# Two running sums a chunk, one joint addition for two units, the multiplication of y on VectorE

### What is the reference?

```python
k = (x @ Wk + bk).reshape(Bv, Tv, N_HEAD, LATENT)
v = (x @ Wv + bv).reshape(Bv, Tv, N_HEAD, LATENT)
qc = jnp.einsum('bthd,dl->bthl', q, Wc)
att = jnp.einsum('bthl,bshl->bhts', qc, k) * SCALE
att = jnp.where(causal[None, None], att, -jnp.inf)
att = jax.nn.softmax(att, axis=-1)
y = jnp.einsum('bhts,bshl->bthl', att, v).reshape(Bv, Tv, N_HEAD * LATENT)
return y @ Wo + bo
```

### What was edited?

Each chunk has two sums, one of its even and one of its odd units, in one tile of 128 x 2 x 2 x 512; there are two such tiles in place of four of half the size, and chunks take them in turn. In chunks 1 to 3 the first four units are taken by two additions, unit 0 with unit 2 and unit 1 with unit 3, without a copy; from there to the diagonal one addition of 128 x 2048 adds two units. On the diagonal each unit is added alone. `denominators` is called once a chunk, for two sums of two heads, so four times a pair; its result is copied and sent each time, and VectorE adds the two parts ahead of the reciprocal. VectorE multiplies y, in two halves at units 23 and 26. Cut to its core:

```diff
-    GROUPS = NCH // 2
+    DEN_AFTER = (8, 14, 26)
+    SCALE_AT = (LAST[2], LAST[2] + 3)
...
-        probs = [place(f"probs{i}", [P, 2, CH], fp32, probs_bytes + i * 4 * 2 * CH) for i in range(NP_BUF)]
+        probs_all = place("probs", [P, NP_BUF, 2, CH], fp32, probs_bytes)
+        probs = [probs_all[:, i] for i in range(NP_BUF)]
+        probs_two = [probs_all[:, 2 * i:2 * i + 2] for i in range(NP_BUF // 2)]
         acc_bytes = region("acc_bytes", NCH * 4 * 2 * CH)
-        acc = [place(f"acc{i}", [P, 2, CH], fp32, acc_bytes + i * 4 * 2 * CH) for i in range(NCH)]
-        den_bytes = region("den_bytes", 4 * GROUPS * CH)
-        den = place("den", [P, GROUPS, CH], fp32, den_bytes)
+        acc = [place(f"acc{i}", [P, 2, 2, CH], fp32, acc_bytes + i * 4 * 4 * CH) for i in range(2)]
+        den_bytes = region("den_bytes", 4 * 2 * CH)
+        den = place("den", [P, 2, CH], fp32, den_bytes)
         w_q_low = place("w_q_low", [P, KT, C], f32r, den_bytes)
         w_kc_low = place("w_kc_low", [P, KT, C], f32r, den_bytes + 4 * KT * C)
-        den_c, rden_c = sb("den_c", [P, 2 * T // P]), sb("rden_c", [P, 2 * T // P])
+        den_c, den_both = sb("den_c", [P, 4, T // P]), sb("den_both", [P, 2, T // P])
+        rden_c = sb("rden_c", [P, 2, T // P])
...
+            def send_den(n, c):
+                sp.wait_ge(den_copied, n * NCH + (c + 2 + 1))
+                sp.dma_start(den_scratch[:, c, :], den[0:P:32, c % 2, :]).then_inc(den_sent[c % 2], 16)
+
             def reciprocals(n):
 
-                for g in range(GROUPS):
-                    sp.wait_ge(den_copied, n * GROUPS + (2 + g + 1))
-                    sp.dma_start(den_scratch[g], den[0:P:32, g, :]).then_inc(den_sent, 16)
-                sp.wait_ge(den_sent, n * (16 * GROUPS) + (16 * GROUPS + 48))
-                spread = "g r (a c) -> (g r a) c"
-                sp.dma_start(den_c[:], den_scratch.rearrange(spread, c=2 * T // P)).then_inc(den_back, 16)
+                send_den(n, NCH - 1)
+                for i in range(2):
+                    wait_alone(sp, den_sent[i], n * (8 * NCH) + (8 * NCH + 16))
+                spread = "r c (a k) -> (c a) r k"
+                sp.dma_start(den_c[:], den_scratch.rearrange(spread, k=T // P)).then_inc(den_back, 16)
                 sp.wait_ge(rden_made, n + 1)
-                sp.dma_start(rden_scratch.rearrange(spread, c=2 * T // P), rden_c[:]).then_inc(rden_sent, 16)
-                sp.wait_ge(rden_sent, n * 16 + 16)
-                sp.wait_ge(y_scaled, n + 1)
+                sp.dma_start(rden_scratch.rearrange(spread, k=T // P), rden_c[:]).then_inc(rden_sent, 16)
+                wait_alone(sp, rden_sent, n * 16 + 16)
+                wait_alone(sp, y_scaled, n * 2 + 2)
                 for h in range(2):
-                    src = rden_scratch.rearrange("g (c h) n -> h (g c) n", h=2)[h:h + 1]
                     sp.dma_start(rden[h * LAT:(h + 1) * LAT, :, :],
-                                 src.to_broadcast([LAT, NCH, CH])).then_inc(rden_back, 16)
...
+                        for c in range(NCH - 1):
+                            send_den(n, c)
...
-            def denominators(n, g):
-                last_unit = LAST[2 * g + 1]
-                pe.wait_ge(summed, n * NU + (last_unit + NP_BUF + 1))
-                pe.wait_ge(den_copied, n * GROUPS + (g + 1))
+            def denominators(n, c):
+                pe.wait_ge(summed, n * NU + (LAST[c] + NP_BUF + 1))
+                pe.wait_ge(den_copied, n * NCH + (c + 1))
                 for r in range(4):
-                    last = mm(pd[32 * r:32 * (r + 1), g, :], ones[:], acc[2 * g + r // 2][:, r % 2, :],
+                    last = mm(pd[32 * r:32 * (r + 1), c % 2, :], ones[:], acc[c % 2][:, r // 2, r % 2, :],
                               start=True, stop=True)
                 last.then_inc(den_made, 1)
...
-                        if first == 6:
+                        if first == 4:
                             with pe.If(pp > 0):
-                                denominators(n0 - 1, GROUPS - 1)
-                        if first % NU == LAST[1] + 3:
-                            denominators(n0 + first // NU, 0)
-                        if first == NU + 6:
-                            denominators(n0, GROUPS - 1)
-                denominators(b * PAIRS + (PAIRS - 1), GROUPS - 1)
+                                denominators(n0 - 1, NCH - 1)
+                        if first == NU + 4:
+                            denominators(n0, NCH - 1)
+                        if first % NU in DEN_AFTER:
+                            denominators(n0 + first // NU, DEN_AFTER.index(first % NU))
+                denominators(b * PAIRS + (PAIRS - 1), NCH - 1)
...
-            def den_copy(n, g):
-                act.wait_ge(den_made, n * GROUPS + (g + GROUPS + 1))
-                act.wait_ge(den_sent, n * (16 * GROUPS) + 48)
-                A(den[:, g, :], pd[:, g, :], ACT.Copy).then_inc(den_copied, 1)
+            def den_copy(n, c):
+                act.wait_ge(den_made, n * NCH + (c + 2 + 1))
+                act.wait_ge(den_sent[c % 2], n * (8 * NCH) + (16 * (c // 2) + 16))
+                A(den[:, c % 2, :], pd[:, c % 2, :], ACT.Copy).then_inc(den_copied, 1)
...
-                        if u == LAST[1] + 8:
-                            den_copy(n, 0)
+                        for c in range(NCH - 1):
+                            if u == DEN_AFTER[c] + 5:
+                                den_copy(n, c)
...
-                def scale_y(n, p):
-                    pool.wait_ge(rden_back, n * 32 + 32)
-                    pool.wait_ge(y_copied, n * NCH + (NCH + 2))
-                    y = slots[:, bass.ds(p, 1), :].rearrange("p o n -> p (o n)")
-                    g.tensor_tensor(y, y, rden[:].rearrange("p a b -> p (a b)"), ALU.mult).then_inc(y_scaled, 1)
...
-                            if u == LAST[2]:
-                                if par == 0:
-                                    with pool.If(pp > 0):
-                                        scale_y(n0 - 1, the_pair_before(pp))
-                                else:
-                                    scale_y(n0, pp * 2)
...
-                    v.reciprocal(rden_c[:], den_c[:]).then_inc(rden_made, 1)
+                    v.tensor_tensor(den_both[:], den_c[:, 0:2, :], den_c[:, 2:4, :], ALU.add).then_inc(den_added, 1)
+                    dve.wait_ge(den_added, n + 1)
+                    v.reciprocal(rden_c[:], den_both[:]).then_inc(rden_made, 1)
+
+                def scale_y(n, p, half):
+                    dve.wait_ge(rden_back, n * 32 + 32)
+                    dve.wait_ge(y_copied, n * NCH + (NCH + 2))
+                    y = slots[:, bass.ds(p, 1), half * (T // 2):(half + 1) * (T // 2)].rearrange("p o n -> p (o n)")
+                    last = v.tensor_tensor(y, y, rden[:].rearrange("p a b -> p (a b)")[:, half * (T // 2):(half + 1) * (T // 2)],
+                                           ALU.mult)
+                    last.then_inc(y_scaled, 1)
 
                 with dve.Fori(0, PAIRS // 2) as pp:
                     n0 = b * PAIRS + pp * 2
                     for par in range(2):
                         n = n0 + par
                         for u, (c, j, off, diag) in enumerate(UNITS):
+                            first, both = FIRST[c], acc[c % 2]
+                            w = u - first
                             if diag:
                                 dve.wait_ge(masked, n * NDIAG + (DIAG[u] + 1))
-                            else:
+                            elif w < 4 or w % 2:
                                 dve.wait_ge(exped, n * NU + (u + 3))
-                            if u in FIRST:
-                                dve.wait_ge(den_made, n * GROUPS + (c // 2 + 1))
-                                v.tensor_copy(acc[c][:], probs[u % NP_BUF][:]).then_inc(summed, 1)
-                            else:
+                            if w == 0:
+                                dve.wait_ge(den_made, n * NCH + (c + 1))
+                            if c == 0 and w < 2:
+                                if w == 1:
+                                    v.memset(both[:, 1, :, 0:off], 0.0)
+                                v.tensor_copy(both[:, w, :, off:], probs[u % NP_BUF][:, :, off:]).then_inc(summed, 1)
+                            elif diag:
                                 dve.wait_ge(summed, n * NU + (u + NP_BUF))
-                                a = acc[c][:, :, off:]
+                                a = both[:, w % 2, :, off:]
                                 v.tensor_tensor(a, a, probs[u % NP_BUF][:, :, off:], ALU.add).then_inc(summed, 1)
+                            elif 2 <= w < 4:
+                                v.tensor_tensor(both[:, w % 2], probs[(u - 2) % NP_BUF][:], probs[u % NP_BUF][:],
+                                                ALU.add).then_inc(summed, (1, 3)[w % 2])
+                            elif w % 2 and w > 4:
```

(53 more changed lines are left out.)

### What does the profiler show before the change?

The page is one execution under the profiler, slowest core; times in us unless marked ns, Lnnn a source line. Parts: engine busy times, 40 slices in busy tenths (PEclk is TensorE's granted clock), DMA queues, the critical chain, the costliest instruction groups (busy, mean ns, idle before and its releaser), DMA issues.

```text
span 1327.0 us, 21438 instructions
## 1 busy us (share of the span) xinstructions
PE 1220.2 (92%) x6356; PEld 617.6 (47%) x6356; DVE 1044.8 (79%) x1285; ACT 756.9 (57%) x924; POOL 367.0 (28%) x377
## 2 busy tenths in 40 slices
PE   6999699998999998999999996999998998998997
PEld 5777433333233333369767772333333333332986
DVE  4876288988989889887878663888989889889774
ACT  3434176677777777662343424776767776777422
POOL 3152012433334234321011321233234334333110
PEclk9999899999999999999999997999999999999999
DMA  7043904154163251110220556064162342401101
GB/s 258 0 191 131 176 17 82 41 105 71 42 113 43 70 94 50 33 49 33 67 65 1 190 116 145 1 114 55 58 113 36 77 82 50 94 33 32 50 33 64
DMA packets 43302, 101.93 MB, mean 77 GB/s; under 512 B 10272, under 2 KB 18592, under 8 KB 36512
## 3 DMA queue, kind: packets, MB, share of 16 engines
q1 hardware_dynamic: 43232, 101.09, 33.3%
HBM read 58.87 MB, written 25.43 MB: 64 GB/s over the span
## 4 chain that ended last, share of the span: by engine, by line
PE 69%; DVE 8%; issue 8%; ACT 7%; POOL 4%; DMA 2%; POOLq 0%; DVEq 0%; ACTq 0%; SPq 0%
PE pc L548 33%; PE pa L535 7%; PE pd L486 6%; ACT probs L783 6%; PE pb L535 5%; POOL probs L885 3%; PE pd L557 2%; PE pc L660 2%; PE pd L474 2%; PE pc L460 2%; PE pb L451 2%; PE pb L505 2%; DVE acc L1127 2%; PE pc L505 1%; DVE stats L926 1%
## 5 line engine op out<-in xcount | busy, mean ns | idle before, releaser
L1127 DVE TENSOR_TENSOR acc<-acc,probs 128x1024 f32<-128x1024 f32 (+3 forms) x576 | 670.2, 1163 | 114.7 <-POOL probs L885 45.2
L548 PE MATMUL pc<-probs,vb 128*64 128x512 f32 (+3 forms) x2560 | 554.2, 549 | 15.7 <-POOL probs L885 12.5
L783 ACT ACTIVATE probs<-pa 128x1024 f32<-128x1024 f32 x320 | 300.9, 940 | 246.7 <-PE pa L535 228.3
L885 POOL TENSOR_SCALAR_AFFINE_SELECT probs<-probs 128x256 f32<-128x256 f32 x256 | 209.3, 837 | 588.4 <-ACT probs L783 587.7
L783 ACT ACTIVATE probs<-pb 128x1024 f32<-128x1024 f32 (+1 forms) x320 | 273.5, 855 | 38.3 <-PE pa L535 20.9
L548 PEld LDWEIGHTS pc<-probs,vb 128*64 128x64 f32 x2560 | 154.4, 137 | 271.4 <-issue 174.9
L535 PE MATMUL pa<-qs,ks 49*128 49x512 f32 (+1 forms) x640 | 155.0, 481 | 23.3 <-ACT probs L783 9.6
L535 PEld LDWEIGHTS pa<-qs,ks 49*128 49x128 f32 x640 | 60.4, 185 | 236.4 <-ACT probs L783 126.8
L535 PE MATMUL pb<-qs,ks 49*128 49x512 f32 (+2 forms) x640 | 121.6, 376 | 42.8 <-ACT probs L783 42.4
L535 PEld LDWEIGHTS pb<-qs,ks 49*128 49x128 f32 x640 | 61.4, 189 | 66.1 <-ACT probs L783 64.2
L875 POOL TENSOR_TENSOR slots<-slots,rden 128x2048 f32 x14 | 69.7, 4978 | 15.8 <-DMA rden<-rden_scratch 15.8
(11 more groups left out here) (132 smaller groups left out, 1380.1 us busy)
## 6 DMA issues: line engine op xcount, KB each, us to landing
vb<-slots SPq DMA_DIRECT2D x16, 1024.0 KB, 11.3
rden<-rden_scratch SPq DMA_DIRECT2D x32, 512.0 KB, 6.0
qs<-qk_scratch SPq DMA_DIRECT2D x96, 128.0 KB
ks<-qk_scratch SPq DMA_DIRECT2D x96, 128.0 KB
qk_scratch<-q_parts SPq DMA_DIRECT2D x8, 1024.0 KB, 4.1
qk_scratch<-k_parts SPq DMA_DIRECT2D x8, 1024.0 KB, 4.2
x_sb<-in_x SPq DMA_DIRECT2D x8, 512.0 KB, 3.5
out<-x_sb SPq DMA_DIRECT2D x8, 512.0 KB, 3.0
```

Source lines behind the costliest of these rows:

```text
L548: last = mm(pc[h * LAT:(h + 1) * LAT, c % 2, off:], vb[par][:, j, h * LAT:(h + 1) * LAT], probs[u % NP_BUF][:, h, off:], start=u in FIRST, ...
L783: A(probs[u % NP_BUF][:, :, off:], scores[u % 2][:, :, off:], ACT.Exp, scale=SCALE).then_inc(exped, 1)
L885: g.affine_select(out=tile, in_=tile, compare_op=ALU.is_ge, fill=0.0, base=0, pattern=[[0, 2], [1, P]], channel_multiplier=-1).then_inc(ma ...
L1127: v.tensor_tensor(a, a, probs[u % NP_BUF][:, :, off:], ALU.add).then_inc(summed, 1)
```

### How fast was the old version?

| What | Before |
|---|---|
| Time, median of 3 runs (range) | 1329.82 us (1328.87 to 1330.87) |
| Profiled execution: time, span | 1328.74 us, 1327.0 us |
| TensorE matmul busy | 1220.2 us, 92% of the span |
| VectorE busy | 1044.8 us, 79% |
| ScalarE busy | 756.9 us, 57% |
| GpSimd busy | 367.0 us, 28% |
| VectorE additions L1127, all shapes | 576, 670.2 us |
| VectorE copies L1123 | 64, 45.6 us, mean 712 ns |
| GpSimd multiplications L875 | 14, 69.7 us, mean 4978 ns |
| TensorE scores (L535, pb) waiting for exp L783 | 42.4 us in 64 waits |
| TensorE values (L548) waiting for masks L885 | 12.5 us in 44 waits |
| Mean granted TensorE clock | 0.987 of full speed |

### What happened to the run time?

Change in run time: +1.2%.

| What | Before | After |
|---|---|---|
| Time, median (range) | 1329.94 us (1328.87 to 1330.87, 4 runs) | 1345.24 us (1344.48 to 1345.79, 4 runs) |
| Span of the profiled execution | 1327.0 us | 1344.0 us |
| TensorE matmul busy | 1220.2 us | 1244.8 us |
| VectorE busy | 1044.8 us | 910.1 us |
| GpSimd busy | 367.0 us | 261.3 us |

The ratio is 1.0115 (95% interval 1.0103 to 1.0127): the kernel became 1.15% slower, though VectorE was busy for 135 us less. VectorE got its relief, and TensorE paid for it. These lines of the page of the kernel after are the additions (joint ones of 2048, single ones, the first two of a chunk), TensorE's denominators and the masks; the columns are line, engine, operation, shapes and count, then busy us and mean ns, then the engine's idle time ahead of them with its main releaser.

What follows compares the result with a forecast made beforehand. TensorE was taken to bound the attention loop. Costs of 32 + 10 + 2 us less 38 us won back gave +6 us, less some 3 us of slack +3 us: 1333 us, 80% between 1317 and 1346 us.

Steps and rivals of the forecast that it cites:

- 3 us of slack: Attention loop: the longer steps give ScalarE and VectorE some 3 us, taken off the sum of +6 us.
- Each call costs TensorE 1.0 us, 32 us in all: Denominators: each call stretches TensorE's step from 2.53 to 3.53 us; two more calls in 16 pairs add 32 us.
- Chunk 1 can't begin its sum before the last denominators are made, 0.6 us a pair, 10 us: Start of chunk 1: with two sum tiles, its first units' buffers come free late, 0.6 us a pair, 10 us.
- 2.7 us a pair are won back, 38 us: GpSimd's multiplication of y: 1.36 us lost at TensorE, 1.3 us in masks and next chunk's start, removed in 14 pairs.
- A joint addition holds the first mask back, 2 us: Diagonal: a joint addition holds back GpSimd's first mask, some 0.1 us a pair more, 2 us.
- strongest way to a faster kernel: Sum tile comes free without waiting, and VectorE, never behind, ends the 12.5 us of mask waits: about 1316 us.
- VectorE's own savings are off the path: Attention loop: VectorE is near TensorE's bound but not it, so most of what it saves is off the path.
- VectorE's new work fits into what it saves: VectorE: its own multiplications and joint additions fit into what it saves by the copies left out.

### Why was the prediction right in direction and too low in size?

The forecast was 1333 us with 1317 to 1346 us, from +44 us of costs, -38 us of time won back and -3 us of slack. Measured were 1345.2 us against 1329.9 us: +15.3 us, 0.8 us inside the upper end of the range. The mechanisms were the right ones; that the number stayed within the range was partly luck, for two terms were off by some 7 us each, both the same way.

In what follows a pair of heads has 40 units of 128 keys in four chunks, and a step is the time from TensorE's scores of one pair of units to those of the next, named by its first unit.

- **The main cause of the slowdown.** TensorE bounds attention, and the change puts two costs on it: four calls of denominators a pair of heads in place of two, and a sum tile that comes free late, because there are two tiles in place of four. With the two added calls left out the changed kernel took 1322.2 us (-23.1), with a third tile 1328.7 us (-16.5), with both 1305.5 us (-39.8). Against these 39.6 us stands one gain: with the multiplication of y alone moved from GpSimd to VectorE, the old kernel took 1306.5 beside 1330.6 us, 24.1 us less. 1329.9 - 24.1 + 23.1 + 16.5 = 1345.4 us, and 1345.2 was measured. The sum closes because the joint additions, apart from the tile wait, come out at about nothing (1305.5 us with the whole change less its two costs, 1306.5 us with the multiplication alone moved).
- **"Each call costs TensorE 1.0 us, 32 us in all": right for a call, too much for the sum.** A full step with a call is 3.53 us after as before, against 2.53. But a call also gives VectorE 1.0 us to catch up. The one after unit 27 stands where exp waits for VectorE: in the changed kernel 0.5 us of it hides, and in the old kernel with two calls added at these places nearly all of it did, 0.85 to 1.0 us (+16.6 us for two calls a pair, not 32). The 3 us of slack that the prediction took off stood for this effect, and were too few.
- **"Chunk 1 can't begin its sum before the last denominators are made, 0.6 us a pair, 10 us": the mechanism was right, the term too small.** VectorE waits 5.5 us and exp 2.7 us there; the steps of TensorE from units 8 and 10 are 1.1 us longer than with a third tile, and the run with it was 16.5 us faster. The prediction gives no working for its 0.6 us. In the trace the delay is not over with the first exp: the next scores wait 0.19 and 0.53 us for exp in their turn.
- **"2.7 us a pair are won back, 38 us": this is the term that was furthest off.** Half of it was read (1.36 us at the buffer that exp waits for) and is confirmed, 3.90 to 2.54 us. The other half, 1.3 us laid to VectorE still being behind in the masks and at the next chunk's start, was 0.84 us: 0.75 us in the last step of the pair (2.78 to 2.03) and 0.09 us in the last step of chunk 2 (2.12 to 2.03). Nothing was won at the start of chunk 1: the step from unit 6 is 3.70 us in the old kernel and 4.69 us, with a call of 1.0 us, in the new one. It is 0.5 us longer than the same steps of chunks 2 and 3 (3.22 us) because ScalarE's copy of y (0.59 us) stands there between two exps, not because of VectorE. So 2.2 us a pair came back, 31 us. Of these, 7 us are there only as long as the call after unit 27 is (the 0.5 us that it covers), which leaves the 24 us above.
- **The sum.** With calls taken in full, it is 32 + 16.5 - 31 = +17.5 us, and by the runs 23.1 + 16.5 - 24.1 = +15.5 us; +15.3 us was measured. Against the forecast of +3 us, the gain was 7 us too high, the tile wait 6.5 us too low, and the 2 us for masks were not there.
- **"A joint addition holds the first mask back, 2 us": not seen.** The last diagonal step of chunk 2 went from 2.12 to 2.03 us, and the waits of the values for masks from 12.5 to 0.8 us. So one half of what the prediction called its strongest way to a faster kernel came true (the waits for masks end); the other half, a sum tile that comes free without anybody waiting, did not.
- **"VectorE's own savings are off the path": right in sum.** VectorE is busy for 135 us less, some 55 us of which were only an addition standing still under each multiplication on GpSimd (below). But without the two costs the whole change gives 1305.5 us, and the multiplication alone moved, with the long sums, 1306.5 us. That VectorE's new work fits into what it saves held only with the added calls: without them exp waits 0.65 us a pair for a joint addition behind the multiplication.

Why does the multiplication on GpSimd cost so much? While it runs, a VectorE addition of two tiles stands still. In the old kernel's timeline of VectorE, one addition of 1.22 us starts 0.85 us into the multiplication (501.91, 4.94 us) and ends 1.08 us after it:

```profile
502.76 5.17 DVE L1127 TENSOR_TENSOR acc<-acc,probs 128x1024 f32<-128x1024 f32 x1 [0.31 <-ACT probs L783]
```

So 3.95 us of VectorE's time are lost in this pair, where doing the multiplication itself takes it 2 x 1.22 us. Over the run, the 384 additions of this shape took 527.3 us, some 58 us more than at 1.22 us each, where 14 x 3.95 are 55 us. The Trainium skill states this rule in "SBUF — State Buffer", section "Who interferes with whom": a VectorE instruction with two inputs in SBUF and a GpSimd instruction that reads SBUF exclude each other, and the later one waits until the first ends. By that rule VectorE loses the time however short its own addition is, and the trace agrees: in the changed kernel with the multiplication back on GpSimd, which took 1386.3 us, an addition of 0.42 us took 4.64 us.

### What carries over to other kernels?

Count what a change adds to the engine that bounds the stage before what it saves on another: here the shorter sums on VectorE gave nothing, and two calls of 1.0 us a pair on TensorE gave +23 us. Halving the number of buffers can make a wait even if the work gets shorter; follow who frees the buffer, and then through every engine down to the bounding one. And a term read in one step and a term read in the next may cover the same time: an added instruction on the bounding engine hides where that engine would have waited for one that is catching up.

### What did the runs show of the hardware that was not expected?

- GpSimd's multiplication stops VectorE's two-input additions wholly, rather than slowing them: 5.17 us for one of 1.22 us, and 4.64 us for one of 0.42 us in the run with the new sums. It cost 24 us in the old kernel and 41 us in the new one, where VectorE was caught in the addition for unit 23 with units 24 to 27 not yet added, so that no buffer could come free. There the step from unit 28 took 5.74 us in place of 3.53 us, 31 us in 14 pairs. The other 10 us match what the clock of the next point cost.
- In that run TensorE's clock fell in some pairs. After a wait of 1.94 us for exp, TensorE's eight value matmuls took 3.23 us in place of 1.94, and the busy time by stretches gives the granted clock (the third number from the right) as 1.00, 0.96, 0.50 and 0.79:

```profile
526.00:529.00 3.00, 1.97 (x10) 0.47 (x6) 3.00 (x2) 0.20 (x2) 2.43 (x1) 1.00 0.00 0
529.00:531.00 2.00, 1.09 (x6) 0.57 (x8) 1.89 (x2) 2.00 (x3) 0.00 (x0) 0.96 0.00 0
531.00:533.00 2.00, 2.00 (x7) 0.28 (x4) 0.77 (x2) 1.28 (x2) 0.00 (x0) 0.50 0.00 0
533.00:536.00 3.00, 3.00 (x18) 0.72 (x18) 1.70 (x1) 0.62 (x1) 0.00 (x0) 0.79 0.00 0
```

  0.50 is the lower of its two levels, 1.2 GHz. The step is about 7.4 us in two of the seven pairs with a multiplication in the first batch row and in four of the seven in the second, and 5.7 us in the other eight. So the stall can cost 1.6 us more than itself, some 10 us in this run. It need not: in another pair the same wait of 1.94 us was followed by a clock of 1.00 throughout, and no run here shows what decides between the two. The prediction had no such term, and the kernel after needs none: its mean clock is 0.989.
- Joining two additions saves 2 x 1.222 - 2.293 = 0.15 us. The Trainium skill, "VectorE: DVE Perf Modes", in its section on the TRN2 errata, gives an fp32 addition of N elements a partition (N + 151) / 0.96 ns. An estimate by this formula is 1.224 us for 1024 and 2.291 us for 2048 elements, and the trace agrees with both to 2 ns.
